# Attention mask by 32x32 tiles from rotated copies, with a reordered prelude

**Profile.** The page is one execution under the profiler, slowest core; times in us unless marked ns, Lnnn a source line. Parts: engine busy times, 40 slices in busy tenths (PEclk is TensorE's granted clock), DMA queues, the critical chain, the costliest instruction groups (busy, mean ns, idle before and its releaser), DMA issues.

```text
span 278.8 us, 5890 instructions; the slowest of 8 cores (274.8 to 278.8 us)
## 1 busy us (share of the span) xinstructions
PE 226.4 (81%) x2292; PEld 143.1 (51%) x2292; DVE 210.7 (76%) x600; ACT 131.6 (47%) x285; POOL 85.5 (31%) x87
## 2 busy tenths in 40 slices
PE   4789988899987777887985787989899959995790
PEld 1445444544444555676653443556566734871670
DVE  1799999989998668889999644556664453899993
ACT  3067565557656468898773400333344322341330
POOL 3203344223968111122129800000000041762731
PEclk9599999999999799999998975699999975997996
DMA  6950000000000000000000000000000000000011
GB/s 128 311 155 4 0 0 2 1 0 2 1 0 0 2 0 1 4 1 0 2 1 0 0 2 0 2 5 2 2 5 2 2 2 2 0 0 38 6 63 48
DMA packets 2332, 5.56 MB, mean 20 GB/s; under 512 B 256, under 2 KB 512, under 8 KB 2176
## 3 DMA queue, kind: packets, MB, share of 16 engines
q1 hardware_dynamic: 2304, 5.19, 6.5%
HBM read 4.14 MB, written 1.05 MB: 19 GB/s over the span
## 4 chain that ended last, share of the span: by engine, by line
DVE 40%; PE 32%; issue 12%; ACT 7%; POOL 4%; DMA 3%; DVEq 1%; POOLq 0%; SPq 0%
DVE ffn_xo L1573 3%; DVE norm_z L155 3%; DVE attn_top L1261 3%; DVE gru_split L483 3%; DMA wt_gru_pack<-in_gru_pack 3%; PE bankA L1136 3%; DVE gru_rn L526 2%; DVE gru_state L556 2%; ACT att_probs L755 2%; DVE gru_kept L551 2%; PE bankB L1126 2%; DVE h L155 2%; PE bankH L1230 2%; PE bankG L1219 2%; DVE gru_split L481 2%
## 5 line engine op out<-in xcount | busy, mean ns | idle before, releaser
L144 POOL TENSOR_TENSOR norm_rstd<-norm_vareps,minus_half 128x4 f32<-128x4 f32 x16 | 16.7, 1046 | 54.7 <-DVE norm_vareps L130 54.7
L144 POOL TENSOR_TENSOR ffn_norm_rstd<-ffn_norm_vareps,minus_half 128x4 f32<-128x4 f32 x4 | 4.3, 1078 | 72.5 <-DVE ffn_norm_vareps L130 72.5
L1261 DVE TENSOR_REDUCE attn_top<-bankA 128x4 f32<-128x512 f32 x16 | 11.0, 690 | 20.2 <-PE bankB L1136 18.1
L120 DVE BATCH_NORM_STATS2 norm_stats<-x_sb 128x6 f32<-128x128 f32 x64 | 13.9, 279 | 4.9 <-DMA x_sb<-in_x 4.6
L1241 ACT ACTIVATE attn_probs<-bankC 128x512 f32<-128x512 f32 x11 | 6.5, 595 | 22.0 <-PE bankD L1136 22.0
L573 POOL TENSOR_TENSOR gru_zh<-gru_z,gru_state 128x512 f32<-128x512 f32 x8 | 10.2, 1270 | 21.1 <-ACT gru_z L454 21.1
L1136 PE MATMUL bankB<-k,q 32*128 32x128 f16 x192 | 15.2, 231 | 0.0
L1136 PE MATMUL bankA<-k,q 32*128 32x128 f16 x192 | 15.2, 231 | 0.0
L155 DVE TENSOR_SCALAR norm_z<-x_sb,norm_mv,norm_rstd 128x128 f32<-128x128 f32 x48 | 14.4, 363 | 0.4 <-POOL norm_rstd L144 0.3
L1136 PEld LDWEIGHTS bankA<-k,q 32*128 32x128 f16 x192 | 12.4, 97 | 2.0 <-issue 2.0
L1573 DVE SCALAR_TENSOR_TENSOR ffn_xo<-ffn_centred,ffn_rstd,ffn_lifted 128x128 f32<-128x128 f32 x16 | 11.5, 775 | 1.2 <-DVE ffn_centred L1560 1.2
(11 more groups left out here) (345 smaller groups left out, 746.3 us busy)
## 6 DMA issues: line engine op xcount, KB each, us to landing
pack<-in_pack SPq DMA_DIRECT2D x1, 1030.5 KB, 11.2
x_sb<-in_x SPq DMA_DIRECT2D x4, 256.0 KB, 10.0
adj<-in_adj SPq DMA_DIRECT2D x4, 256.0 KB, 10.6
out<-ffn_xo SPq DMA_DIRECT2D x3, 256.0 KB, 2.3
wt_gru_pack<-in_gru_pack SPq DMA_DIRECT2D x1, 579.0 KB, 7.4
row_pack<-in_row_pack SPq DMA_DIRECT2D x1, 384.0 KB, 12.8
out<-ffn_xo SPq DMA_DIRECT2D x2, 128.0 KB, 1.9
```

What stands on the lines that cost most here:

```text
L120: nc.vector.bn_stats(norm.stats[i % 2][:, g, :], x[:, graph(g)])
L144: nc.gpsimd.tensor_tensor(norm.rstd[s][:], norm.vareps[s][:], w["minus_half"][:], ALU.pow).then_inc(norm.rstd_ready, 1)
L1261: nc.vector.reduce_max(top[m][:, pair, 4 * half:4 * half + 4], by_graph(s1_b[u % 2][:]), AX.X).then_inc(top_ready, 1)
```

**Starting point.**

| | before |
|---|---|
| median of 3 runs | 279.97 us (279.0 to 281.07) |
| the profiled execution: its own time | 280.55 us |
| its span on the slowest core | 278.8 us |
| spans of the 8 cores | 274.8 to 278.8 us |
| TensorE matmul busy | 226.4 us, 81% |
| TensorE weight load busy | 143.1 us, 51% |
| VectorE busy | 210.7 us, 76% |
| ScalarE busy | 131.6 us, 47% |
| GpSimd busy | 85.5 us, 31% |
| chain that ended last, by engine | DVE 40%, PE 32%, issue 12%, ACT 7% |

**Task.**

```python
allowed = (adj > 0) | (jnp.swapaxes(adj, 1, 2) > 0) | eye
q, k, v = jnp.split(x @ Wqkv.T + bqkv, 3, axis=-1)        # 8 heads of 16 features
scores = jnp.einsum('bhqd,bhkd->bhqk', q * scale, k)
scores = jnp.where(allowed[:, None], scores, -jnp.inf)
ctx = jnp.einsum('bhqk,bhkd->bhqd', softmax(scores), v)
x = _layernorm(x + ctx @ Wo.T + bo, ln1_g, ln1_b)
x = _layernorm(x + relu(x @ W1.T + b1) @ W2.T + b2, ln2_g, ln2_b)
```

**Modification.** The mask of a bank becomes four matmuls of a 32x32 identity tile, one for each 32 rows of the output, in the row group of the unit's own head pair. Since an output row block needs other partitions of `barred` than the row group has, SyncE makes three copies of `barred`, rotated by 32, 64 and 96 partitions, six transfers a set. The masks of all banks of a round are issued together, column group by column group, after all waits. The masked q of set 0 stays on VectorE, later in its order; those of sets 1 to 3 go to ScalarE. Query units 6 and 7 use banks C and D; the transposed maxima go to a key bank, and `shift` is made at another place. The first query pair goes ahead of the last projection, and GpSimd's residual waits for the first shift.

```diff
 def project(...)
-            if p == 0:
-                dve.wait_ge(wt.marks_ready, 5)
-            dve.wait_ge(low_ready[0], p + 1)
+        def heads():
+            dve.wait_ge(wt.marks_ready, 5)
+            dve.wait_ge(low_ready[0], 1)
             for par in range(2):
-                nc.vector.tensor_scalar(q[p][par][:], q16[p % 2][:], w["head_mark"][:, par:par + 1], None,
-                                        ALU.mult).then_inc(heads_ready, 1)
+                nc.vector.tensor_scalar(q[0][par][:], q16[0][:], w["head_mark"][:, par:par + 1], None,
+                                        ALU.mult).then_inc(first_heads, 1)
...
+        def heads(p):
+            if p == 1:
+                act.wait_ge(wt.marks_ready, 5)
+            act.wait_ge(low_ready[0], p + 1)
+            for par in range(2):
+                nc.scalar.activation(q[p][par][:], q16[p][:], ACT.Copy,
+                                     scale=w["head_mark"][:, par:par + 1]).then_inc(later_heads, 1)
 def attend(...)
+    turned = [barred] + [sb(f"turned{r}", [P, GRAPHS, P], BF16) for r in range(1, TILES)]
+    def query_bank(n):
+        return s2_b[n % 2] if n in (6, 7) else s1_b[n % 2]
+    def top_bank(m):
+        return s2_b[m * UNITS % RING] if m else s2_b[2]
+        def turn(m):
+            sp.wait_ge(proj.barred_ready, m + 1)
+            for r in range(1, TILES):
+                for dst, src in ((slice(0, P - Q * r), slice(Q * r, P)), (slice(P - Q * r, P), slice(0, Q * r))):
+                    sp.dma_start(graphs_of(turned[r], m)[dst], graphs_of(barred, m)[src]).then_inc(turned_in[m], 16)
-        def bar(bank, n):
-            m, half, _ = at(n)
-            nc.tensor.matmul(bank[:].rearrange("p (g r n) -> p g r n", g=2, r=2), w["minus_ident"][:],
-                             graphs_of(barred, m)[:, 2 * half:2 * half + 2].unsqueeze(2).broadcast_to([P, 2, 2, P]),
-                             start=True, stop=False)
+        def bars(sides):
+            for c in range(TILES):
+                for bank, n in sides:
+                    m, half, pair = at(n)
+                    rows = slice(Q * pair, Q * (pair + 1))
+                    links = graphs_of(turned[(c - pair) % TILES], m)[rows, 2 * half:2 * half + 2]
+                    nc.tensor.matmul(bank[Q * c:Q * (c + 1)].rearrange("p (g r n) -> p g r n", g=2, r=2),
+                                     w["minus_ident"][rows, rows], links.unsqueeze(2).broadcast_to([Q, 2, 2, P]),
+                                     start=True, stop=False)
         def scores(first, ahead):
-            for n in (first, first + 1):
+            asked, keyed = (ahead, ahead + 1) if ahead < ALL else (), (first, first + 1)
+            for n in asked:
+                await_query(n)
+            for n in keyed:
                 await_key(n)
-                bar(s2_b[n % RING], n)
-            asked = bar_queries(ahead)
+            bars([(query_bank(n), n) for n in asked] + [(s2_b[n % RING], n) for n in keyed])
+            if first == 0:
+                pe.wait_ge(shift_ready, 1)
             shifts(first)
-            all_scores(asked, (first, first + 1))
+            all_scores(asked, keyed)
+            if (first + 2) % UNITS == 0 and first + 2 < ALL:
+                turn_top((first + 2) // UNITS)
 def write_engines(...)
 @ gpsimd
+            pool.wait_ge(attn.shift_ready, 1)
             for slot in range(SETS):
                 p.residual(slot)
 @ tensor
-            for slot in range(SETS - 1):
+            for slot in range(SETS - 2):
...
+            p.queries(SETS - 2)
+            p.keys(SETS - 2)
+            p.values(SETS - 2)
+            p.turn_h(SETS - 1)
+            t.queries(0)
+            p.mask(SETS - 2)
             p.queries(SETS - 1)
             p.keys(SETS - 1)
-            t.queries(0, 2)
+            t.queries(2)
             p.values(SETS - 1)
-            t.queries(2, 4)
+            t.queries(4)
+            t.queries(6)
             p.mask(SETS - 1)
-            t.queries(4, AHEAD)
+            t.queries(8)
+            t.turn_top(0)
 @ scalar
             for slot in range(SETS):
-                p.slot(slot, meanwhile=(lambda: a.slot(2 * SETS + 1, None)) if slot == 0 else None)
+                p.slot(slot, meanwhile={0: lambda: a.slot(2 * SETS + 1, None), SETS - 1: lambda: p.heads(1)}.get(slot))
+            p.heads(2)
             for n in range(ALL_UNITS):
+                if n == 6:
+                    p.heads(3)
 @ vector
+            p.heads()
             for slot in range(STREAMS, SETS - 1):
                 p.lows(slot)
+            t.query_maxima(0, 2)
             p.lows(SETS - 1)
-            t.query_maxima(0, AHEAD)
+            t.query_maxima(2, 8)
+            t.make_shift(0)
+            t.query_maxima(8, AHEAD)
             t.clear()
...
             for n in range(ALL_UNITS + 3):
-                if n % 2 == 0 and n + AHEAD <= ALL_UNITS:
+                if (n + 2) % attn.UNITS == 0 and n + 2 < ALL_UNITS:
+                    t.make_shift((n + 2) // attn.UNITS)
+                if n % 2 == 0 and n + AHEAD < ALL_UNITS:
                     t.query_maxima(n + AHEAD, n + AHEAD + 2)
```

More of the change, by code:

```diff
@@ L21 @@
 Q = 2 * HD
+TILES = P // Q
 BLOCKS_OF_PAIR = 2 * G
@@ L946, in additive_attention, with project @@
     return parts
-def project(nc, mk, w, norm, links, hT, hT_ready, wt, att, q, k, v, h, barred, banks):
+def project(nc, mk, w, norm, links, hT, hT_ready, wt, att, q, q16, k, v, h, barred, banks):
     sem = mk.sem
-    q16 = mk.sb2("q16", [P, 2, NB], F16)
     zk_b, q_b, v_b, mask_b = (banks["C"], banks["D"]), (banks["E"], banks["F"]), banks["G"], banks["H"]
@@ L963, in project @@
     hi_ready, low_ready = [sem("q_hi_ready"), sem("k_hi_ready")], [sem("q_low_ready"), sem("k_low_ready")]
-    heads_ready = sem("heads_ready")
+    first_heads, later_heads = sem("first_heads"), sem("later_heads")
     v_ready, barred_ready, ones_set = sem("v_ready"), sem("barred_ready"), sem("ones_set")
     def parts_of(p):
-        return q16[p % 2], k[p]
+        return q16[p], k[p]
     def gpsimd(pool):
@@ L1042, in slot @@
             for i in range(2):
-                if i == 0:
-                    after(act, heads_ready, 2 * (p - 1))
                 act.wait_ge(qk_mm[i], p + 1)
@@ L1055, in slot @@
             bar(p)
+        def heads(p):
[5 more added lines that the diff above has]
+                                     scale=w["head_mark"][:, par:par + 1]).then_inc(later_heads, 1)
         parts = Parts()
-        parts.take_h, parts.slot = take_h, slot
+        parts.take_h, parts.slot, parts.heads = take_h, slot, heads
         return parts
@@ L1068, in lows @@
                                                op0=ALU.add, op1=ALU.subtract).then_inc(low_ready[i], 1)
-            if p == 0:
-                dve.wait_ge(wt.marks_ready, 5)
-            dve.wait_ge(low_ready[0], p + 1)
+        def heads():
+            dve.wait_ge(wt.marks_ready, 5)
+            dve.wait_ge(low_ready[0], 1)
             for par in range(2):
-                nc.vector.tensor_scalar(q[p][par][:], q16[p % 2][:], w["head_mark"][:, par:par + 1], None,
-                                        ALU.mult).then_inc(heads_ready, 1)
+                nc.vector.tensor_scalar(q[0][par][:], q16[0][:], w["head_mark"][:, par:par + 1], None,
+                                        ALU.mult).then_inc(first_heads, 1)
         parts = Parts()
-        parts.lows = lows
+        parts.lows, parts.heads = lows, heads
         return parts
@@ L1082, in project @@
     parts.low_ready, parts.v_ready, parts.barred_ready, parts.h_ready = low_ready, v_ready, barred_ready, h_ready
-    parts.ones_set, parts.heads_ready = ones_set, heads_ready
+    parts.ones_set, parts.first_heads, parts.later_heads = ones_set, first_heads, later_heads
     return parts
@@ L1099, in attend @@
     rounded = sb("rounded", [P, P], F16)
+    turned = [barred] + [sb(f"turned{r}", [P, GRAPHS, P], BF16) for r in range(1, TILES)]
+    turned_in = mk.per_set("turned_in")
     spread = sb("spread", [P, PAIRS, 4, BLOCKS_OF_PAIR])
@@ L1121, in attend, with sync @@
     oT_ready, o_turned, inv_done, ctx_ready = (sem(n) for n in ("oT_ready", "o_turned", "inv_done", "ctx_ready"))
-    def tensor(pe, proj):
-        def bar(bank, n):
-            m, half, _ = at(n)
-            nc.tensor.matmul(bank[:].rearrange("p (g r n) -> p g r n", g=2, r=2), w["minus_ident"][:],
-                             graphs_of(barred, m)[:, 2 * half:2 * half + 2].unsqueeze(2).broadcast_to([P, 2, 2, P]),
-                             start=True, stop=False)
+    def sync(sp, proj):
+        def turn(m):
[3 more added lines that the diff above has]
+                    sp.dma_start(graphs_of(turned[r], m)[dst], graphs_of(barred, m)[src]).then_inc(turned_in[m], 16)
+        parts = Parts()
+        parts.turn = turn
+        return parts
+    def tensor(pe, proj):
+        def bars(sides):
[7 more added lines that the diff above has]
```

(66 more changed lines are left out.)

**Forecast.** VectorE was taken to bound the kernel before the first four-bank round, TensorE and VectorE nearly evenly in the rounds. Prelude gains of 5.3 and about 2 us, 7.3 in sum, and 0 for the rounds gave 272.5 us, range 267.5 to 278.5.

**After the run.** The edit saved 3.7% of the run time.

The changed kernel took 269.50 us, median of 4 runs (268.47 to 270.72), against 280.05 us before; the ratio is 0.9625, interval 0.957 to 0.9681. It is 10.5 us, 3.8%, faster. The comparisons use undisturbed runs alone; of the kernel with the tiles alone only the lowest run, 288.18 us, is one, so it has no ratio.

A forecast was written before the change was run, and what follows sets the result against it.

The forecast's parts named there:

- The prelude gains 7.3 us: Ahead of the attention rounds: 5.3 us from masks, normalisations and maxima, plus about 2 us from the early first query pair.
- Three parts of the sum: In the prelude: q masks of 1.10 and 1.54 us, normalisations 1.35 us less, one 1.29 us pair of maxima; together 5.3 us.
- the 1.35 forecast: In the prelude: four normalisations fall from 2.48 to about 1.13 us if the GpSimd residual slowed them, 1.35 us less.
- the 1.29 forecast: In the prelude: with own banks for query units 6 and 7, one 1.29 us pair of maxima leaves the path.
- The q masks of sets 1 to 3 left VectorE: In the prelude: masks of sets 1 and 3, 1.10 and 1.54 us, go to ScalarE, which waits there.
- GpSimd's residual slows VectorE: In the prelude: the residual, if it slowed VectorE's normalisations, costs 1.35 us, won by moving it behind the first shift.
- The sixteen tiles overlap; the masks take 0.45 us for 0.87: In the rounds on TensorE: if the tiles overlap, four masks of about 0.87 us take about 0.45.
- The rounds gain nothing, as all masks wait for both maxima: In the rounds: scores, maxima and masks in series hold each near the old 2.8 us; 0 taken for all rounds.
- The copies by DMA are hidden: In the transfers of the rotated copies: a set's lead hides them; no time was charged.
- The other side: tiles that do not overlap, 283.5 us: In the rounds: eleven lose some 0.6 us each, the prelude gives only 3; slower by over 1% had chance 0.06.
- the early first query pair: In the prelude: run in a gap ahead of the last projection, its pair of maxima hidden, about 2 us more, an estimate.

**Why the prediction was right, and where it missed.**

The main cause of the gain is the new order of the prelude, the work ahead of the attention rounds, and not the tiles. With that order and the old full masks the kernel took 264.01 us, 16.6 us less than the kernel before beside it; with the tiles alone in the old order its lowest run was 288.18 us, 7.6 us more. Together they give 269.50 us: the order wins some 16 us and the tiles take some 5.5 back. The forecast of 272.5 us came as near as 3.0 us partly by luck. It put the prelude's gain some 5.7 us too low, and it did not see that the slowest core would lose 1.6 us in the rounds and 0.6 behind them (from the slowest core before to the slowest core after).

- **The prelude gains 7.3 us.** This is the step that missed: a term mis-sized. The first maximum of attention units 8 and 9, from which the rounds are counted here, moved from 172.80 to 159.75 us, 13.0 us (the first four-bank masks, now behind these maxima, moved 11.6). Three parts of the sum held. The normalisations of set 3 fell from 2.48 to 1.11 us, 1.4 for the 1.35 forecast. With banks of their own the maxima of units 6 and 7 follow those of 4 and 5 after 1.2 us instead of 2.5, 1.3 us for the 1.29 forecast. The q masks of sets 1 to 3 left VectorE; with them put back the kernel took 271.91 us, which is the right direction, within the spread. That GpSimd's residual slows VectorE holds too: with it put back the kernel took 273.38 us, 3.9 us more. But of the 1.9 us that VectorE's rows show there only 0.4 is in the normalisations (1.54 for 1.11 us); 1.4 is in the q masks of set 0 (2.31 for 0.88).

  Three terms were left out, 3.9 us of the 5.7 that were missing. The largest is the shift, 2.2 us. Before, the turned maxima of set 0 lay in bank B, so the masks of units 8 and 9 waited for the shift made from them, until 170.76 us, and their maxima started 4.9 us behind those of units 6 and 7 (167.91 to 172.80). After, the turned maxima lie in a key bank and the scores of units 8 and 9 are made meanwhile; their maxima still stand behind the shift on VectorE, but start after 2.6 us (157.11 to 159.75). The second is the q mask of set 0, which held 0.87 us of the chain before, ahead of the normalisations of set 2; these start 0.8 us earlier after. The third is the value projection of set 2, 0.8 us: before, it came behind 3.09 us of idle TensorE, with a granted clock of 0.67 from 152 to 156 us, and took 1.71 us of the chain; after, it is issued ahead of the transposition of set 3, so that it fills that wait, and took 0.89 us at a clock of 1.00.

In the chain of waits of the kernel before those terms read so:

```profile
141.04 0.87 DVE q L1073 x2
...
151.35 1.71 PE bankG L1023 x8
...
169.23 0.24 DVE attn_spread L1266
169.51 0.49 PE bankB L1186
...
170.76 0.61 PE bankB L1126
```

and in that of the kernel after so:

```profile
146.79 0.89 PE bankG L1023 x8
...
159.15 0.30 DVE attn_rounded L1309
159.48 0.04 DVE attn_shift L1311
```

- **The sixteen tiles overlap; the masks take 0.45 us for 0.87.** Right, and better than forecast: 0.37 us at full clock. At the low clock of round 0 one tile took 0.58 us for 0.37.
- **The rounds gain nothing, as all masks wait for both maxima.** Right as a sum, 51.8 to 53.5 us before and 51.4 to 54.3 after, but by luck: two changes cancel that the forecast did not have. A tiled round at full clock takes 2.8 us, as forecast. But with the new order and full masks the rounds take 48.8 us on every core, and TensorE's granted clock, which was at 0.50 in the first rounds of every core before, stays at 1.00. The tiles give that gain back, mostly by the clock: with them it fell to 0.50 on every core in the first rounds, and with full masks on none. Eight filler matmuls, whose result nobody reads, brought 3.2 us of the 5.5 back. Issuing the tiles of the key banks ahead of the wait for the maxima brought 1.6 us between the medians, with the clock low as before; its interval touches that of the changed kernel, so this is a direction and not a size.
- **The copies by DMA are hidden.** No wait for them ends last in the chain that was read; what they cost by themselves was not tried, and the 5.5 us that the tiles take back includes it.
- **The other side: tiles that do not overlap, 283.5 us.** They did overlap: sixteen start within 0.06 us. The loss that the tiles do bring came mostly by another way, through the engine's clock, which the prediction did not name.

What stays open is the remaining 1.8 us of the prelude, and what the early first query pair brought for the 2 us estimated: it was not run alone, nor were the banks for units 6 and 7 and the key bank for the turned maxima, whose figures above are read from the rows.

**What to carry to other kernels.**

A faster form of an operation is worth nothing where its engine then waits, and here, on TensorE, it was worth less than nothing: look at the granted clock by stretch on all cores before and after, since the slowest core sets the time. When a change bundles an order and an operation, run each alone; here one was worth some 16 us and the other cost some 5.5. Ahead of a serial stage, see which engine runs beside VectorE: here moving GpSimd's work out of a critical stretch gave 3.9 us without making anything smaller.

**What the runs showed of the hardware.**

Less work on TensorE made the kernel slower. Four full masks per round, with the rest of the new order, held the clock at 1.00 on all eight cores from 148 to 196 us, with 0.94 us of idle TensorE ahead of round 0's query masks. The same masks as sixteen tiles let it fall to 0.50 on every core, on seven of them behind an idle stretch of 2.01 us there, and it came back after 7 us on some cores and after 17 on the slowest. With the key tiles issued ahead of the wait the idle stretch was 1.72 us and the clock still fell on every core. With filler the clock stayed up through the first rounds on all five cores that had it when the filler began, with 1.15 us of idle TensorE there; on the other three it had fallen before the filler. The Trainium skill (TensorE: Matmul & The Clock Gate, "HAM oscillation — how this bites in real kernels") tells of a kernel whose waits between bursts of matmuls throttle its clock, and of a restructuring that keeps the engine busy as the remedy; the traces here agree, with filler as the remedy: 0.50 without it against 1.00 on five cores with it, and 269.50 against 266.27 us.

Two kinds of VectorE operation from SBUF alone slowed down beside GpSimd, and one that reads PSUM did not. With GpSimd busy for 4.89 of the 5 us from 145 to 150 us, two q masks took 2.31 us for 0.88 and four normalisations 1.54 for 1.11, while the low part of k stayed at 0.74 us. The loss is no constant: beside GpSimd in the kernel before the same four normalisations took 2.48 us. The Trainium skill (SBUF — State Buffer, "Who interferes with whom") states that a VectorE instruction in a two-port mode and GpSimd exclude each other and that one with at most one SBUF input outside those modes does not contend; these rows agree, though no row shows in which mode the slowed ones ran.
